# Adding the upper half of each group's first score product by an accumulating DMA

**Trace summary.** How to read it: one execution, slowest core, us unless ns; L and a number is a source line. 1 busy time by engine, 2 the same in 40 slices (tenths; PEclk the granted TensorE clock), 3 DMA queues, 4 the chain that set the end, 5 groups by cost and what they waited for, 6 DMA issues and landing times.

```text
span 888.9 us, 15664 instructions
## 1 busy us (share of the span) xinstructions
PE 789.5 (89%) x5051; PEld 687.6 (77%) x5051; DVE 634.5 (71%) x1171; ACT 367.7 (41%) x754; POOL 613.4 (69%) x390
## 2 busy tenths in 40 slices
PE   4899999999999999748898797899999999999763
PEld 3688888888888888637595565778999899998661
DVE  5289999999998998958668556224666566667863
ACT  4314141414242311128668243444565565565420
POOL 0979797979797979550274577774677755557881
PEclk9999999999999999869999999999999999999997
DMA  4850101010101031027152111122555545547785
GB/s 165 293 176 0 48 1 48 1 48 1 47 4 44 14 106 24 1 71 244 57 167 71 39 52 46 55 87 66 153 157 158 159 150 159 156 140 219 228 271 182
DMA packets 61163, 91.29 MB, mean 103 GB/s; under 512 B 25904, under 2 KB 36416, under 8 KB 60704
## 3 DMA queue, kind: packets, MB, share of 16 engines
q1 hardware_dynamic: 51584, 70.95, 26.2%
q0 software_dynamic: 8640, 17.84, 5.8%
q10 hardware_dynamic: 864, 1.57, 0.5%
HBM read 64.11 MB, written 35.67 MB: 112 GB/s over the span
## 4 chain that ended last, share of the span: by engine, by line
PE 39%; POOL 6%; ACT 4%; DVE 4%; issue 3%; DMA 1%; ACTq 0%; POOLq 0%; SPq 0%; DVEq 0%
PE ps L972 12%; PE ps L940 6%; PE ps L931 5%; PE ps L961 3%; PE ps L963 3%; PE ps L962 3%; POOL results_scratch L850 3%; ACT feed_space L1052 2%; PE ps L949 1%; PE ps L901 1%; PE ps L920 1%; PE ps L980 1%; PE ps L893 1%; POOL feed_space L859 1%; POOL feed_space L857 1%
## 5 line engine op out<-in xcount | busy, mean ns | idle before, releaser
L221 POOL TENSOR_TENSOR attend_qk_prod<-attend_qkv 128x2048 f32<-128x2048 f32 x64 | 235.5, 3706 | 63.1 <-ACT attend_qkv L295 63.1
L552 PE MATMUL ps<-attend_qk_prod,ident 128*128 128x256 f32 x1024 | 228.7, 381 | 0.0
L552 PEld LDWEIGHTS ps<-attend_qk_prod,ident 128*128 128x128 f32 x1024 | 194.7, 191 | 28.9
L850 POOL DMA_INDIRECT results_scratch<-feed_space,feed_ex x142 | 141.1, 994 | 80.7 <-DVE feed_space L1364 48.7
L836 POOL DMA_INDIRECT slots_scratch<-feed_h_rows,feed_slot x128 | 126.3, 987 | 92.1 <-DVE feed_slot L1269 53.8
L1082 ACT ACTIVATE feed_space<-ps,b 128x256 f32<-128x256 f32 x284 | 111.5, 475 | 123.9 <-PE ps L963 123.8
L421 DVE TENSOR_REDUCE attend_sums<-attend_pv_prod_dve 128x128 f32<-128x2048 f32 x48 | 107.7, 2271 | 0.0
L414 DVE TENSOR_TENSOR attend_pv_prod_dve<-ps,attend_qkv 128x2048 f32<-128x2048 f32 x48 | 107.2, 2259 | 0.0
L961 PE MATMUL ps<-feed_x_split,w_high 128*128 128x256 f32 x284 | 87.2, 307 | 7.5 <-issue 5.9
L972 PE MATMUL ps<-feed_w,feed_space 128*128 128x128 f32 x688 | 85.1, 277 | 5.8 <-issue 5.7
L295 ACT ACTIVATE attend_qkv<-ps 128x384 f32<-128x384 f32 x64 | 31.4, 491 | 133.8 <-PE ps L542 133.8
(11 more groups left out here) (225 smaller groups left out, 1328.3 us busy)
## 6 DMA issues: line engine op xcount, KB each, us to landing
feed_w<-in_w_parts SPq DMA_DIRECT2D x43, 256.0 KB, 3.0
slots_scratch<-in_blank SPq DMA_DIRECT2D x8, 1153.8 KB, 18.5
feed_ex<-slots_scratch SPq DMA_DIRECT2D x71, 130.0 KB
mod_rows<-in_w_parts SPq DMA_DIRECT2D x28, 256.0 KB
attend_x<-in_x SPq DMA_DIRECT2D x8, 512.0 KB, 5.1
o_scratch<-attend_out SPq DMA_DIRECT2D x8, 512.0 KB, 4.1
merged<-in_x SPq DMA_DIRECT2D x8, 512.0 KB, 3.7
merged<-o_scratch SPq DMA_DIRECT2D x8, 512.0 KB, 5.7
```

Source lines behind the costliest of these rows:

```text
L221: nc.gpsimd.tensor_tensor(qk_prod[c % QK_RING][:, :, :, :], q.unsqueeze(3).to_broadcast([P, D, H, H]), kk.unsqueeze(2).to_broadcast([P, D, ...
L552: last = nc.tensor.matmul(score[g][:, j, :], ident[:, :], flat(qk_prod[c % QK_RING][:, d, :, :]), start=d == 0, stop=d == D - 1)
L850: nc.gpsimd.indirect_dma_start(scr["results"], bass.IndirectOffsetOnAxis(ap=to(ex[m % RX])[:, q, :], axis=0), y[b][:, q, :], None).then_in ...
```

**Timings so far.**

- median of 3 runs: 888.66 us
- profiled execution, its own time: 890.76 us
- span of its profile: 888.9 us
- mean granted clock of TensorE: 0.975
- busy: TensorE / VectorE / GpSimd / ScalarE: 789.5 / 634.5 / 613.4 / 367.7 us
- score sums on TensorE (L552), first and last start: 27.0 and 363.5 us
- from one batch's row maxima of group 1 to the next batch's: 150.37 to 193.79: 43.42 us

**Task.**

```python
n, s, e = x.shape            # 8, 1024, 128
h, d = 16, 8
Q, K, V = proj(Wq, bq), proj(Wk, bk), proj(Wv, bv)   # (n, h, s, d)
scores = einsum('nqhd,nkhd->nhqk', Q, K) / sqrt(d)
attn = softmax(scores, axis=-1)
out = einsum('nhql,nlhd->nqhd', attn, V)
```

**Patch.** Of the first chunk of each group (chunks 0 and 4 of a batch), the products of d 4 to 7 are added to those of d 0 to 3 in SBUF by a DMA that accumulates, issued by GpSimd. GpSimd first waits for its own product and does a multiply of one element per partition. TensorE waits for that DMA instead of for the product, and sums four parts instead of eight. All other chunks are as before.

```diff
+        FOLDED = (0,)
+        fold_mark = sb("fold_mark", [P, 1])
+        folded = [sem(f"qk_folded{j}") for j in FOLDED]
...
                         q.unsqueeze(3).to_broadcast([P, D, H, H]), kk.unsqueeze(2).to_broadcast([P, D, H, H]),
                         ALU.mult).then_inc(qk_prod_ready, 1)
+                    if j in FOLDED:
+                        half = qk_prod[c % QK_RING]
+                        pool.wait_ge(qk_prod_ready, k + 1)
+                        nc.gpsimd.tensor_tensor(fold_mark[:, :], ident[:, 0:1], ident[:, 0:1], ALU.mult)
+                        pool.dma_start(half[:, 0:D // 2, :, :], half[:, D // 2:D, :, :],
+                                       accum_op=ALU.add).then_inc(folded[FOLDED.index(j)], 16)
...
+            pool.wait_ge(ident_in, 16)
             score_products(0, 0, 0)
...
-                    pe.wait_ge(qk_prod_ready, CU * v + j + 1)
-                    for d in range(D):
+                    terms = D
+                    if j in FOLDED:
+                        terms = D // 2
+                        pe.wait_ge(folded[FOLDED.index(j)], 16 * v + 16)
+                    else:
+                        pe.wait_ge(qk_prod_ready, CU * v + j + 1)
+                    for d in range(terms):
                         last = nc.tensor.matmul(score[g][:, j, :], ident[:, :],
-                                                flat(qk_prod[c % QK_RING][:, d, :, :]), start=d == 0, stop=d == D - 1)
+                                                flat(qk_prod[c % QK_RING][:, d, :, :]), start=d == 0, stop=d == terms - 1)
```

**Predicted.** In attention, TensorE, VectorE and GpSimd were taken as nearly full at 43.42 us a batch, VectorE setting the pace after the change. 888.7 - 6 (TensorE) + 3 (start) + 7 (division) = about 892 us, range 879 to 905.

**Effect.** The kernel now needs 8.8% more time.

The changed kernel took 968.78 us (median of 4 runs, 967.39 to 971.07) beside 888.81 us of the kernel before (median of 4). The ratio is 1.0879, 95% interval 1.0854 to 1.0904: slower by about 80 us, far outside the range of 879 to 905 us.

A forecast was written before the change was run, and what follows sets the result against it.

The forecast's parts named there:

- the short division of each batch: VectorE's 0.56 us division in the gap before GpSimd's next product: would wait up to 2.5 us, about 7 us in all.
- the other division, of 3.07 us: VectorE's division where GpSimd was multiplying, ending as a product ended; no added time, 1 us shorter in the faster case.
- a division gets in at the next product's end: VectorE's division (L441) against GpSimd's products: the one of 3.07 us ended as a product ended.
- 3 us once for the first accumulating DMA: At the very start there is less room to hide the 512 KB DMA: 3 us charged once.
- TensorE did not wait for it after the first batch: Steady state hides the added DMA: 7.7 us are there; a load of that size landed in 5.1 us.
- The work that it adds on GpSimd: Small multiply and DMA issue before GpSimd's next product: 1.3 us twice per batch, against 5.9 us of idle time.
- The gain, forecast at 6 us: TensorE's sums: 3.5 us less per batch, only about 0.9 us reaching the end; 6 us over some 7 batches.

**Why the prediction of 892 us was wrong.**

**The main cause: VectorE shut out behind a DMA issue.** The kernel went from 888.81 to 968.78 us mainly because GpSimd issues a DMA in the middle of its run of products, and from then on VectorE's operations with two inputs in SBUF find no opening between the products until GpSimd waits or stops. VectorE's 16 divisions of the value sums by the row sums took 27.0 us before and 87.9 us after, seven of them 8.2 to 15.5 us each instead of 3.0 to 3.6, and VectorE, busy for 260.10 of 280 us before, had little idle time to take this from. With a DMA of 512 bytes in place of the 512 KB, and all eight parts summed by TensorE, the kernel took 944.47 us, with divisions of up to 12.0 us. The wait and the one-element multiply without a DMA gave 890.85 us and no division over 3.9 us. The whole change, with GpSimd also waiting for the end of each of its products, gave 894.62 us and none over 3.2 us. So the issue does it, not the bytes and not TensorE's shorter sums, and the gaps between products undo it.

**The step that failed.** The prediction named the right instruction, VectorE's division, and had its wait wrong in two ways. First, it saw the cost at the short division of each batch: the gap ahead of GpSimd's next product would close, and that division would wait up to 2.5 us, on average 1 us a batch, 7 us in all. The gap did close, from 0.97 to 0.13 us in the batch after 188.75, but the division still began first and stayed at 0.56 us in every batch. What grew was the other division, of 3.07 us, for which it put no added time. Second, it took as a rule that a division gets in at the next product's end, from that one division, which ended 0.43 us behind such an end. Behind a DMA issue the divisions passed up to four ends. Measured, the divisions and the offset operation, which the prediction leaves out, grew by 76.1 us (60.9 and 15.2), of which 5.7 us lie under the late start, where VectorE waited anyway. GpSimd issued no DMA in this stage before the change, so the rows before could not show the effect; the rule was carried over to a case that they did not hold. (The terms of the sum, 888.7 - 6 + 3 + 7, give 892.7 us; that changes nothing here.)

The Trainium skill, in "SBUF — State Buffer", section "Who interferes with whom", says that a VectorE instruction with two SBUF inputs contends with a GpSimd instruction that reads SBUF. In "A bandwidth-pool intuition that's wrong (but worth ruling out)" it says that two operations which slow each other stall and don't share bandwidth; its example is a DMA of GpSimd's that was blocked until a VectorE operation had ended. The trace before agrees, with the sides exchanged: VectorE's division waited to the product's end and then took 0.43 us. The value products of VectorE, with one input in PSUM, took 2259 ns before and after. The traces with a DMA issue do not fit a wait that ends with the other operation: with 512 bytes, 7.96 us through the end of one product and the whole of the next; the measurement decides.

**The start.** The prediction charged 3 us once for the first accumulating DMA. It landed after 18.7 us, beside eight fills of 1153.8 KB issued from 24.30 on; TensorE waited 16.86 us for it, the first row maxima came 17.8 us late, the second 15.7 us late. This term was mis-sized by a factor of five: a load of that size had landed in 5.1 us elsewhere in the run, but the page before shows the DMA engines busy for 8 tenths of the slice from 22 to 44 us. It isn't regained: with GpSimd waiting for the end of each product, leaving the DMA out of the first batch as well took the kernel from 894.62 to 880.3 us (ratios 1.0051 and 0.9883, so 15 us of 889). Leaving it out of the first group only, without those waits, brought some 12 us, as TensorE then waited 10.3 us for the second group's DMA. The Trainium skill, in "DMA: Bandwidth & Descriptors", section "Issuing engines are not separate DMA queues", states that DMAs issued by SyncE and by GpSimd run on the same 16 DMA engines and interleave. The landing after 18.7 us beside the fills and a median of 4.6 us over all 16 agree with it.

**What was right.** The accumulating DMA landed in 4.6 us in the median and TensorE did not wait for it after the first batch, as forecast. The work that it adds on GpSimd was estimated at 1.3 us; from the end of the product at 204.14 to the next start at 204.96 it was 0.8 us. The gain, forecast at 6 us, is there once VectorE gets in. With GpSimd waiting for the end of each product, the second to the last row maxima took 301.8 us with eight parts summed everywhere, and 294.4 us with the DMA in all batches but the first: 7.4 us. The latter kernel took 880.3 us in all. So the sum was sound in TensorE's part; the two terms that were far too small are VectorE's wait for GpSimd and the wait for the DMA engines at the start.

**What stays open.** Why a DMA issue has this effect on GpSimd's next instructions isn't shown. The first guess, that they are picked up 0.3 us early, was refuted: with the 512-byte DMA they overlap by 0.04 us as before and still keep VectorE out. That it lasts until GpSimd waits or stops is what all traces here agree with. Whether a single wait behind the DMA would be enough, and whether a DMA at the end of GpSimd's run instead of after its first product would do no harm, was not tried. That the fills made the first DMA late is read from their overlap in time; no run moved the fills.

**What to carry to other kernels.**

Before a DMA is put on GpSimd's queue between its long operations, look in the profile for VectorE operations with two SBUF inputs whose time varies with what GpSimd does; here such a division went from at most 3.6 to 15.5 us. If the DMA must be there, let GpSimd wait for the end of each long operation: the gaps, 0.08 us to 0.4 us each, cost nothing measurable alone (a ratio of 0.9986) and the waits were worth 74 us behind the DMA. Price a DMA on the critical path by what else is on the DMA engines at that moment, not by the median of its size, and leave it out where a bulk transfer runs.

**What the runs showed of the hardware.**

- One DMA issue by GpSimd, even of 512 bytes (0.59 us), keeps VectorE's operations with two SBUF inputs out past one to four ends of GpSimd's next products, up to 15.5 us, until GpSimd waits or stops. In the same changed kernel, an operation that met a run of products begun from idle, with no DMA in it, got in at the first end: it took 3.45 us from 193.04 on, while products began at 188.88 and 192.80 and the next at 196.42.
- It is the operands and not the amount of work that counts: the offset operation of 8 elements, 0.17 us when free, took 9.16 us when it met the products behind the first DMA. VectorE's products of 2048 elements per partition, with one input in PSUM, took 2259 ns with and without the DMA issues.
- TensorE's mean granted clock between 60 and 340 us was 1.00 before (2.4 GHz) and 0.90 after, where TensorE was busy for 231.13 us of 280 instead of 274.12. In one batch after, TensorE stood idle for 4.33 us from 210.10 on, and from 213 to 218 us the clock was 0.50 (1.2 GHz). With GpSimd waiting for each product's end the mean was 0.98 at 264.42 us busy. The mean score matmul went from 381 to 404 ns. Between 150 and 203 us VectorE didn't wait for score sums at all, so no part of the loss is put down to the clock.
